# A mixture-of-experts block after cross-attention: every engine's instruction order laid anew, x kept on chip, and GpSimd instead of VectorE splitting the negated row maxima

## The edit

GpSimd takes `neg_split` from VectorE. The order of all five engines is written anew. x goes to its own place for each block (eight blocks in `xin`, eight in the tail of the w3 buffer, which is filled last), so no x is loaded a second time for blocks 0 to 7. The parts of k go once to DRAM instead of six times, block 0's straight to `kst`. The two bf16 constants are cast by ScalarE. The clearing of `qst` on GpSimd is cut into four. The buffer of slot numbers gets a third place, so that a scatter may come later. GpSimd now splits 11 pieces of `wlo`, not 8.

```diff
@@ sync: prologue
-            for b in range(4):
-                load_x(b)
-            store_k(0, 1, 0, 3)
-            store_k(1, 3, 3, 2)
-            store_k(2, 4, 5, 1)
-            for b in range(4, XR):
-                load_x(b)
-            write_q(0)
-            load_x(XR)
+            load_x(0)
...
+            first_k(0)
+            store_k(0)
...
+            first_k(1)
+            first_k(2)
+            write_q(0)
+            store_k(1)
+            store_k(2)
...
+            stack_q(0)
+            write_q(1)
+            load_k(1)
+            write_q(2)
+            stack_q(1)
@@ gpsimd
-            pool.memset(qst_raw[STRIP:2 * STRIP, :], 0.0).then_inc(q_zero, 1)
+            def clear_q(r, after):
+                if after:
+                    pool.wait_ge(q_last, after)
+                part = slice(r * H * P // 2, (r + 1) * H * P // 2)
+                pool.memset(qst_raw[STRIP:2 * STRIP, part], 0.0).then_inc(q_zero, 1)
...
+            clear_q(0, 0)
+            clear_q(1, 0)
             q_residual2(0)
+            clear_q(2, 1)
             q_residual2(1)
+            clear_q(3, 2)
...
+            def neg_split(b, k):
+                m, r, q = negm[:, b % 2, :], negr[:, b % 2, :], negp[:, b % 2]
+                if k == 0:
+                    pool.wait_ge(max_done, 8 * b + 8)
+                    if b >= 2:
+                        pool.wait_ge(negT_ready, b - 1)
+                    pool.tensor_copy(q[:, 0, :], m).then_inc(neg_step, 1)
+                    return
...
             for i in range(-2, B):
...
+                if i % 2 == 1 and 0 <= i - 3 < B - 2:
+                    root_unit((i - 3) // 2)
...
+                if i % 2 == 1 and 0 <= i - 5 < B - 2:
+                    scatter((i - 5) // 2, 0)
+                if 3 <= i + 5 < B:
+                    q_residual2(i + 5)
                 if 0 <= i - 1 < B:
                     add_res(i - 1)
-                if i % 2 == 0 and i >= 4:
-                    scatter((i - 4) // 2)
...
+                if 0 <= i + 2 < B:
+                    neg_split(i + 2, 0)
...
+                if i % 2 == 1 and 0 <= i - 5 < B - 2:
+                    scatter((i - 5) // 2, 1)
@@ tensor
+                if i >= 0:
+                    e_products(i, 4)
+                if 0 <= i - 1 < B:
+                    y_transpose(i - 1, min(i - 2, B - 1), (i - 4) // 2, (i - 4) // 2)
+                if 0 <= i + 1 < B:
+                    neg_transpose(i + 1, max(2, min(i + 4, B - 1)), min(i, B - 1), (i - 5) // 2)
@@ scalar: iteration and tail
+                if i >= 0:
+                    exps(i, 4)
+                if i % 2 == 1 and 0 <= i - 3 < B - 2:
+                    normal2(i - 3)
...
+            split_hi(23)
+            split_hi(24)
+            split_hi(25)
+            weight_exp(7)
+            split_hi(26)
+            split_hi(27)
+            split_hi(28)
+            split_hi(29)
+            copy_x2T(8)
@@ vector: tail
-            place(LAST)
-            weigh(LAST)
+            place(8)
...
-            for n in range(BY_POOL + 10, N_SPLIT):
-                split_lo(n)
-
+            weigh(8)
+            split_lo(27)
...
```

More of the change, by code:

```diff
@@ new lines, in _ @@
+                if 0 <= i + 2 < B:
+                    neg_split(i + 2, 3)
+                if i % 2 == 1 and 0 <= i - 5 < B - 2:
+                    scatter((i - 5) // 2, 1)
+            root_unit(7)
+            put_tokens(7)
+            split_lo(15)
+            add_seen(6)
+            add_res(15)
+            split_lo(17)
+            add_seen(7)
+            scatter(6, 0)
+            scatter(6, 1)
+            put_tokens(8)
+            scatter(7, 0)
+            split_lo(29)
+            split_lo(25)
@@ L883, in _ @@
[L883 to L898 removed]
+                if i >= 0:
+                    exps(i, 0)
@@ new lines, in _ @@
+                if i == 15:
+                    split_hi(10)
+                if i % 2 == 0 and 0 <= i - 4 < B - 2:
+                    weight_exp((i - 4) // 2)
+                if 3 <= i + 5 < B:
+                    q_part1(i + 5)
+                if i >= 0:
+                    exps(i, 6)
+                if 3 <= i + 5 < B:
+                    q_part2(i + 5)
+                if i % 2 == 1 and 0 <= i - 3 < B - 2:
+                    copy_x2T((i - 3) // 2)
+                if i >= 0:
+                    exps(i, 7)
```

738 lines of the change are left out of this document (448 added, 290 removed).

## The computation

```
x = x + attention(layernorm(x), ctx, ctx)        # per block of 128 tokens: softmax(q k / sqrt(8)) v
xt = layernorm(x).reshape(2048, 256)
probs = softmax(xt @ gate_w.T)                   # 8 experts
weights, indices = top_k(probs, 2); weights /= weights.sum()
h = silu(xt @ w1[e].T) * (xt @ w3[e].T)          # 512 wide, for each chosen expert e
out = x + sum over the 2 experts of weight * (h @ w2[e].T)
```

## Baseline

| | |
|---|---|
| time, median of 3 runs | 503.43 us (502.18 to 504.77) |
| the profiled execution | 502.8 us, of which the span from first to last instruction is 501.0 |
| mean granted TensorE clock | 0.892 of full speed |
| busy: PE, DVE, ACT, POOL | 378.0, 247.6, 195.4, 177.0 us |
| DMA | 52.99 MB, mean 106 GB/s |

### Profiler output for the unedited kernel

How to read it: one execution, slowest core, us unless ns; L and a number is a source line. 1 busy time by engine, 2 the same in 40 slices (tenths; PEclk the granted TensorE clock), 3 DMA queues, 4 the chain that set the end, 5 groups by cost and what they waited for, 6 DMA issues and landing times.

```text
span 501.0 us, 8509 instructions
## 1 busy us (share of the span) xinstructions
PE 378.0 (75%) x2233; PEld 264.8 (53%) x2256; DVE 247.6 (49%) x718; ACT 195.4 (39%) x395; POOL 177.0 (35%) x298
## 2 busy tenths in 40 slices
PE   0155968677868586859351499999999999999990
PEld 0033434334544343433131378888888888888870
DVE  7757848574848485845268532323223232332320
ACT  3213748445646555556544123232232322323220
POOL 9330025065443425261754013232232323323231
PEclk9998979895969988975855599999999999999996
DMA  6465777886785777421115122323333232332311
GB/s 208 112 108 116 180 181 194 207 211 173 199 215 171 207 183 216 107 86 33 69 50 179 42 43 43 54 53 53 53 44 55 48 53 53 51 54 43 43 21 21
DMA packets 47598, 52.99 MB, mean 106 GB/s; under 512 B 18640, under 2 KB 40272, under 8 KB 47568
## 3 DMA queue, kind: packets, MB, share of 16 engines
q1 hardware_dynamic: 39264, 42.00, 32.4%
q0 software_dynamic: 7152, 9.34, 11.8%
q10 hardware_dynamic: 1152, 1.29, 0.8%
HBM read 32.66 MB, written 17.47 MB: 100 GB/s over the span
## 4 chain that ended last, share of the span: by engine, by line
PE 55%; DVE 13%; POOL 9%; issue 8%; DMA 8%; ACT 3%; SPq 1%; ACTq 0%; another core or an unknown queue 0%; POOLq 0%; DVEq 0%
PE bank L716 22%; PE bank L734 13%; POOL slots_d L436 5%; DMA qst<-negT 5%; PE bank L726 3%; PE bank L597 3%; PE bank L584 3%; PE bank L630 2%; DVE wlo L1065 2%; PE bank L561 2%; PE bank L704 2%; DVE negm L994 2%; PE bank L558 1%; DVE identb L1111 1%; DVE stat L939 1%
## 5 line engine op out<-in xcount | busy, mean ns | idle before, releaser
L524 POOL DMA_INDIRECT out_rows<-ys,meta x39 | 60.6, 1555 | 159.6 <-DVE ys L1247 157.1
L994 DVE TENSOR_REDUCE negm<-bank 128x4 f32<-128x512 f32 x128 | 84.6, 680 | 53.3 <-PE bank L561 52.1
L775 ACT ACTIVATE prob<-bank 128x512 f32<-128x512 f32 x128 | 75.9, 597 | 64.3 <-PE bank L584 45.2
L1240 DVE TENSOR_TENSOR gat<-bank,sil 128x512 f32<-128x512 f32 x39 | 27.0, 692 | 112.5 <-PE bank L716 112.5
L734 PE MATMUL bank<-w,gT 128*128 x312 | 73.9, 380 | 0.8 <-ACT gT L917 0.8
L584 PE MATMUL bank<-qst,kst 128*128 128x512 bf16 x106 | 46.3, 442 | 32.4 <-ACT prob L775 25.4
L911 ACT ACTIVATE sil<-bank 128x512 f32<-128x512 f32 x39 | 23.3, 599 | 105.8 <-PE bank L716 105.8
L716 PE MATMUL bank<-whi,xhi 128*128 x156 | 60.3, 468 | 1.2 <-ACT xhi L905 1.2
L734 PEld LDWEIGHTS bank<-w,gT 128*128 128x128 f32 x312 | 56.3, 190 | 7.1 <-issue 1.0
L561 PEld LDWEIGHTS bank<-kst,qst 125*128 125x128 bf16 x512 | 43.9, 107 | 30.0 <-issue 10.5
L561 PE MATMUL bank<-kst,qst 125*128 125x128 bf16 x512 | 54.5, 236 | 0.3
(11 more groups left out here) (119 smaller groups left out, 515.9 us busy)
## 6 DMA issues: line engine op xcount, KB each, us to landing
xs<-slots_d SPq DMA_DIRECT2D x39, 129.0 KB, 2.0
w<-in_w1T SPq DMA_DIRECT2D x8, 512.0 KB, 6.6
w<-in_w3T SPq DMA_DIRECT2D x8, 512.0 KB, 6.7
w<-in_w2T SPq DMA_DIRECT2D x8, 512.0 KB
qparts_d<-qp SPq DMA_DIRECT2D x16, 192.0 KB, 3.6
qst<-qparts_d SPq DMA_DIRECT2D x16, 192.0 KB
xin<-in_x SPq DMA_DIRECT2D x16, 128.0 KB, 4.4
qst<-qparts_d SPq DMA_DIRECT2D x16, 128.0 KB
```

The source lines that it names most:

```text
L524: pool.indirect_dma_start(out, IndirectOffsetOnAxis(ap=meta[:, r4, 0:1].bitcast(I32), axis=0), ys[:, r4, :], None, compute_op=ALU.add).the ...
L775: act.activation(prob[:, k, :], ps_e[k % 2][:, :], ACT.Exp, scale=SCALE).then_inc(exp_done, 1)
L994: dve.tensor_reduce(negm[:, b % 2, g * G:(g + 1) * G], ps_s[(8 * b + g) % 3][:, :].rearrange("p (h t) -> p h t", h=G), AX.X, ALU.max, nega ...
L1240: dve.tensor_tensor(gat[:, u, :], ps_h3[u][:, :], sil, ALU.mult).then_inc(g_done, 1)
```

## Forecast, written ahead of the run

Waits were taken to set the attention's pace, no engine being full, with ScalarE stalled for the late root. 502.8 - 8.2 - 36 - 3.9 + 5.6 gave 460.3; with small hand-over waits 462 us, range 450 to 482.

## Measured

New time over old: 0.9124, so faster.

The changed kernel takes **457.38 us** (median of 4 runs, 456.81 to 461.56) against 502.81 for the kernel before on the same chip: a ratio of 0.9124, 95% interval 0.9045 to 0.9203. The forecast was 462, range 450 to 482. The profiled execution took 456.95 us, its span 455.1. Some executions of a kernel are a few per cent longer at a lower granted clock: the ratios here are of the others and the medians of all, and the traces of three experiments (negT on ScalarE's queue, the prologue, the tail all at once) are of such longer executions.

What follows compares the result with a forecast made beforehand.

Steps and rivals of the forecast that it cites:

- The prologue: Until e_products(0): ScalarE's casts and block 0's direct k bring it to about 37.2, -8.2 us (ends -5 and -11).
- The iterations: Iterations 0 to 14, root now heading the odd iteration: 155 us for 190.9, -36 (ends -46 and -16).
- the pace without the stall: Iterations 0 to 14: between 8.5 and 10.9 us; taken as 10.55 from iteration 3 on, 9.2 for the first three.
- The way of negT: Copy, issue and transfer get about 5.5 us of an iteration; transfer taken as 3.5 to 5, hidden or nearly.
- rival (a): Iterations: the stall goes but negT's transfer sets the pace, -17 for -36, 481 us; chance 0.18.
- The splitting on GpSimd: Attention iterations: four steps of 0.26 us, 1.4 us with gaps, cost nothing, with 2.6 us of cover.
- Iteration 15: Last attention iteration: the 5.85 us stall goes, 10.2 us for 14.1, -3.9 (ends -6 and -2).
- The tail: Last exp to first tile: pad_rows 4 us later, bound moves from pieces to scatter (+1.6), together +5.6 us.
- upper end: Tail's end of +9 us: GpSimd's six pieces lose up to 0.6 each, 3.6 us, beside VectorE's instructions.
- The tiles: Expert tiles, 219.2 us: loop untouched and order inside the same, so counted as they are.

Runs made afterwards that it cites:

- the tail all at once: Changed kernel with weigh(8) ahead of the table, GpSimd's four late wlo pieces given to VectorE, TensorE's wait for pieces behind the first tile's transposes: 454.45 us.
- the root alone cured: Kernel before with one edit: GpSimd queues a unit's whole scatter one iteration later, behind the root; 484.8 us, ratio 0.9608.
- the two runs that disturbed it: Changed kernel with ScalarE issuing negT's transfer itself, 481.9 us; changed kernel with SyncE's weight loads behind load_k, 483.6 us.
- w2's removal: Changed kernel with w2's eight loads issued in iterations 12 to 15, two each, instead of one in each of 4 to 11: 456.09 us.

## Looking back

### Why the prediction was right, and where its steps were not

The forecast of 462 was 4.6 us too high. Its terms were off in both directions: the iterations and the tiles gave more than I counted, the prologue and the tail less.

*The prologue* was to give 8.2 us and gave 6.3, e_products(0) at 39.13 for 37.2. The first score came at 22.6, where I had it; block 1's queries landed at 32.1 for 29.5, because `stack_q(1)` was issued at 25.9 and not 24. Part of that was won back in negT's transfer, 3.5 us for the 4.9 that I took.

*The iterations* were to take 155 us and took 150.4, on the better side but inside the bounds of the step. The mechanism that I named is real and necessary: undone, it costs 26 us. It is not sufficient. The step that failed is the sentence that took the pace without the stall from the even interval of before, under the heading of the root: it counted as the root's gain what needs a second cause. With the root alone cured, the odd intervals are still 12.3 to 15.3 us but for the last, in most of them with 1.5 to 3.8 us of waiting for negT, and the stretch gives 12.0 us of the 40.1. I had the rows for it: the earlier trace rows shows 6.84 us of negT on the chain in an interval that has no root. That the pace of the last twelve intervals came out at 10.4 us for my 10.55 is therefore partly luck; the same sum, made for the kernel with the root alone cured, would have been far off, as my 465 for its 484.8 was.

*The way of negT* I had as what gets tighter, at best nearly hidden. For the issue it was the other way round: SyncE's new order brings it to 0.03 us behind the copy, for up to 3.1 in the run with the root alone cured. That this order, and not another part of the change, is the second cause is argued and not shown: the two runs that disturbed it in the changed kernel came out at 481.9 and 483.6 us, rival (a)'s time, but no run gave it alone to the kernel before. My 3.5 to 5 us for the transfer was good (2.9 to 5.4 in all but one of the waits), "hidden or nearly" was not: 16.7 us of waiting remain. My own sign of rival (a), e_products waiting for negT by microseconds in most iterations, came halfway true: seven of the 15 iterations begin with 1.2 to 3.6 us of it. Rival (a)'s own reason, a loaded share of the engines, was weakened by w2's removal: the share is high and the wait does not follow it, but follows what stands just ahead.

*The splitting on GpSimd* costs nothing, as forecast; its steps take 0.20 to 0.25 us for my 0.26.

*Iteration 15*: 10.2 us forecast, 10.18 measured.

*The tail* was to grow by 5.6 us and grew by 7.0: `pad_rows` at +22.35 for +21.5, then 16.2 for 15.5. The bound changed from VectorE's pieces to the scatter, as the steps had it. The mutual exclusion of VectorE and GpSimd I put in the upper end and into GpSimd's queue, which had 1 us to spare. It struck VectorE, in the table, where nothing was spare, for 3.0 us, and I had not looked there. The direction matters: before, each of four root steps of GpSimd beside VectorE's pieces was held for 0.3 us and then went in between two of them (the earlier trace rows shows the first), while VectorE's step waited for three of GpSimd's pieces on end. The Trainium skill (SBUF — State Buffer, Who interferes with whom) names this exclusion for a two-input VectorE instruction beside GpSimd reading SBUF; the trace agrees, with 3.18 us against 0.20 and 11.22 against 6.11 + 4.91.

*The range.* The prediction says that its steps' own ends add to about 452 and 474. They do not: added one to one they give 441 and 489, so the range of 450 to 482 is narrower than the steps allow.

*The tiles* I counted as they are, and they gave 2.2 us. Their loop is indeed the same: GpSimd's last add begins 209.1 us after the first transpose in both. The end differs: from there the span lasts 7.7 us more for 10.0. The kernel before and both runs made from it end with 218.7 to 219.3 us of tiles, all of the new order with 216.3 to 217.6. GpSimd's wait for its last add is one thing that differs there; no run changed that alone, so it is argued only.

### What to carry to other kernels

When a stall is cured on paper, take the next bound from the stall's own iterations and not from the good ones beside them: two causes that hide each other each look like the whole gain, and only one run with the cause alone and one with it undone tell. In a DMA queue what matters for a small late transfer is what is issued in the few us before it, and a queue's wait can be the gate that keeps the bulk behind it; before freeing it, ask what will run ahead. And large work on GpSimd is only free where VectorE's instructions beside it are of the kinds that it leaves alone; elsewhere each piece costs VectorE what it lasts.

### What the runs showed of the hardware

A queue of its own did not help the small transfer: 24 KB took 7.9 us on ScalarE's queue with queries and a megabyte of weights issued 2.8 to 1.1 us ahead on SyncE's, against 3.85 to 5.24 us on SyncE's own queue with queries 1.7 to 3.9 us ahead and the weights following. VectorE and GpSimd, both splitting 128x512 pieces from SBUF, added up, 11.22 us for 6.11 and 4.91, and the 3.18 us step and the 5.81 us piece show that an instruction of VectorE can wait for three or four of GpSimd's on end, while GpSimd's small root steps (0.52 to 0.57 us for 0.20) each waited for one of VectorE's pieces. It is not only instructions with two inputs that wait. In the changed kernel's timeline, a step with one input of two elements, elsewhere 0.16 us, ends with GpSimd's piece (the Trainium skill, SBUF — State Buffer, Who interferes with whom, counts `tensor_scalar` among those that can take both ports, when their operands meet its conditions; the trace agrees, 1.23 us against 0.16):

```profile
108.94 1.26 POOL L571 TENSOR_TENSOR wlo<-w,whi 128x512 fp32r<-128x512 f32 x1
109.00 1.23 DVE L1170 TENSOR_SCALAR rs<-mv 128x2 f32<-128x2 f32 x1
```

A maximum that reads PSUM is left alone (in the run with the root first, 0.66 us beside a piece, 0.68 in the mean elsewhere), and so are the statistics over 256 elements (0.43):

```profile
88.35 1.26 POOL L478 TENSOR_TENSOR wlo<-w,whi 128x512 fp32r<-128x512 f32 x1
88.42 0.43 DVE L939 BATCH_NORM_STATS2 stat<-x 128x6 f32<-128x256 f32 x1 [0.16 <-POOL x L409]
88.98 0.66 DVE L994 TENSOR_REDUCE negm<-bank 128x4 f32<-128x512 f32 x1
```
